# Dispatch of a mixture of experts moved into the pipeline of the attention before it, with indexed rows

## What was changed

The set-up, the attention and the dispatch become one block with one program per engine (`front`). All 54 slots are written out, and each slot also does one pair's share of the dispatch: adapter down and up, norm, gains, distances, the two largest (by `max` and `max_index`), and for each fourth pair the ranks. The masks of the pooling are read from three rows in DRAM by type instead of being computed for every pair. The normed rows go to `h_dram` in token order; the experts' lists hold only the token and its weight, 8 bytes, scattered by GpSimd after it has split the weights. In the experts, SyncE loads a tile's list and GpSimd gathers the rows by it.

```diff
+    LX, LZ, LY, LN, LB, LH, LD, LE = 7, 8, 9, 10, 14, 15, 16, 17
+    LQ, LP = 18, 19
+    END = NPAIR + LP
...
+        def lift(n):
+            pe.wait_ge(R["ot"], pairs(t - LG + 1))
+            pe.wait_ge(R["x1"], pairs(t - LG))
+            pe.wait_ge(Q["ya"], at(n))
+            pe.wait_ge(Q["zt"], at(n + 1))
+            pe.matmul(G[:, 0:D], ohe[:, n * P:(n + 1) * P], parts[:, 0:D], start=True, stop=False, skip_group_check=True)
+            for h in range(2):
+                last = pe.matmul(G[S * h:S * h + S, 0:D], ZT[:, n % 2, h * S:(h + 1) * S], WU[:, n % 4, h, :],
+                                 start=False, stop=True, skip_group_check=True)
+            last.then_inc(Q["y_ps"])
+        def gains(n):
+            pe.wait_ge(R["sub"], pairs(t - LS + 1))
+            pe.wait_ge(Q["h"], at(n))
+            pe.matmul(Spair[:, 512:1024], ohe[:, n * P:(n + 1) * P], parts[:, D:3 * D], start=True, stop=True).then_inc(Q["gb_ps"])
...
         if f1:
             pool(*f1)
+        if has_pair(t - LY):
+            lift(t - LY)
         if has_pair(n_g):
             project_out(n_g)
+        if has_pair(t - LX) or has_pair(t - LH):
+            turn_rows(t - LX, t - LH)
         if fx:
             inner_layer(fx[0])
+        if has_pair(t - LZ):
+            drop(t - LZ)
+        if has_pair(t - LB):
+            gains(t - LB)
+        if has_pair(t - LD):
+            distances(t - LD)
+        if group(t, LQ) is not None:
+            ranks(group(t, LQ))
         if has_pair(n_v):
             values(n_v)
...
+        s_out[0] = split_weights(io, stage, made, pool, up_dram, dn_dram, between)
+        for g in range(NGROUP):
+            pool.wait_ge(Q["idx"], g + 1)
+            pool.wait_ge(Q["weigh"], 3 * g + 3)
+            carry(pool, spare, carried, g)
+            for c in range(2):
+                for s in range(GT):
+                    pool.indirect_dma_start(meta_dram, bass.IndirectOffsetOnAxis(idx[:, g, c, s:s + 1], 0),
+                                            META[:, g * GT + s, c, :], None).then_inc(scattered, 16)
...
     def transposes(pe, i, j):
-        pe.wait_ge(xr_in[j], at(i + (2 - j), 8))
+        pe.wait_ge(xr_in[j], at(i + (2 - j), 16))
         pe.wait_ge(xlo, at(i))
...
+    def rows_in(pool, i, j, q):
+        for s in range(FS):
+            pool.indirect_dma_start(XR[:, j, s, :], None, h_dram, bass.IndirectOffsetOnAxis(XM[:, q, s, 0:1], 0),
+                                    bounds_check=T - 1, oob_is_err=False).then_inc(xr_in[j], 16)
+
+    def pool_slot(pool, i, j, q):
+        i1, c = i + 1, i * 3 + 1
+        if not (isinstance(i, int) and i == NTILE - 1):
+            pool.wait_ge(xm_in[(q + 1) % 4], at(i1 + (4 - (q + 1) % 4), 4))
+            pool.wait_ge(xT_ps, at(i))
+            carry(pool, spare, carried, c)
+            c = c + 1
+            rows_in(pool, i1, 1 - j, (q + 1) % 4)
         pool.wait_ge(sent[1 - j], at(i - 1 + (1 + j), 16))
-        carry(pool, spare, carried, i * 2)
+        carry(pool, spare, carried, c)
         for s in range(FS):
-            pool.indirect_dma_start(Z[:, j, s, :], None, out,
-                                               bass.IndirectOffsetOnAxis(idx[:, j, s:s + 1], 0),
-                                               bounds_check=T - 1, oob_is_err=False).then_inc(z_in[j], 16)
+            pool.indirect_dma_start(Z[:, j, s, :], None, out, bass.IndirectOffsetOnAxis(XM[:, q, s, 0:1], 0),
+                                    bounds_check=T - 1, oob_is_err=False).then_inc(z_in[j], 16)
         pool.wait_ge(yo, at(i1))
-        carry(pool, spare, carried, i * 2 + 1)
+        carry(pool, spare, carried, c + 1)
...
-        row = sp.value_load(entry(0), min_val=0, max_val=SPARE)
-        if waits:
-            n = i - 1
-            sp.wait_ge(xT_ps, at(n))
-            sp.wait_ge(wdone, at(n))
-        sp.dma_start(XR[:, j, :, :], xs_dram[bass.ds(row, FT), :].rearrange("(s p) w -> p s w", p=P)).then_inc(xr_in[j], 16)
+        if not isinstance(i, int) or i + 1 < NTILE:
+            row = sp.value_load(entry(0, i + 1), min_val=0, max_val=SPARE)
+            if not isinstance(i, int) or i >= 3:
+                sp.wait_ge(sent[1 - j], at(i - 3 + (1 + j), 16))
+            meta_in(sp, row, (q + 1) % 4)
```

More of the change, by code:

```diff
@@ L31 @@
 FAR = 1.0e30
[L34 to L47, removed]
+NP_ = 8
+BN = 128
+E = 8
+GT = 4
+NGROUP = NPAIR // GT
+FT = 256
+CAP = T + FT
+NTILE = 2 * T // FT + E - 1
+SPARE = E * CAP
+NOWHERE = 1 << 20
+EPS = 1e-5
+H = 684
+NFULL = H // P
+HR = H - NFULL * P
+NBLK = 2 * NFULL + 1
+NCH = NFULL + 1
+UW = 2 * KD * NBLK * P
+DW = 2 * NCH * D
+LOW = 64
+FS = FT // P
 def at(x, mul=1):
@@ L63, in carry, with pairs, split_weights, load_up @@
     pool.tensor_tensor(spare[:, 1:2], spare[:, 0:1], spare[:, 0:1], ALU.add).then_inc(carried)
-def setup_and_attention(nc, io, sb, made, dram, ps, ident, x1_dram, beside):
+def pairs(x):
+    return min(max(x, 0), NPAIR)
+def split_weights(io, stage, made, pool, up_dram, dn_dram, between):
+    up, dn, upb, dnb, spare = stage
+    carried = made("split_carried")
+    s_in, s_out, s_do = [made(f"split_in{j}") for j in range(2)], made("split_out"), made("split_do")
+    pool.memset(up[:, :, :, NFULL, :], 0.0).then_inc(s_do)
+    pool.wait_ge(s_do, 1)
+    pool.memset(dn[:, :, NCH - 1, :], 0.0).then_inc(s_do)
+    pool.wait_ge(s_do, 2)
+    pool.memset(spare[:, :], 0.0).then_inc(s_do)
+    pool.wait_ge(s_do, 3)
+    NIN, NDO = 7, 4
+    def load_up(e, j, i, name):
+        rows = io[name][bass.ds(e, 1)].rearrange("o (k p) n -> p (o k) n", p=P)
+        if i == 0:
+            pool.dma_start(up[:, j, :, :, :].rearrange("p k b n -> p k (b n)")[:, :, 0:H], rows).then_inc(s_in[j], 16)
+        else:
+            pool.dma_start(up[:, j, :, NFULL + 1:, :].rearrange("p k b n -> p k (b n)"),
+                                      rows[:, :, 0:NFULL * P]).then_inc(s_in[j], 16)
+            pool.dma_start(up[:, j, :, NFULL, 64:64 + HR], rows[:, :, NFULL * P:H]).then_inc(s_in[j], 16)
+    def load_down(e, j):
+        pick = bass.ds(e, 1)
+        w2 = io["L0_ffn_W2"][pick]
+        pool.dma_start(dn[:, j, 0:NFULL, :],
+                                  w2[:, 0:NFULL * P, :].rearrange("o (c p) d -> p (o c) d", p=P)).then_inc(s_in[j], 16)
+        for low in (0, LOW):
+            pool.dma_start(dn[low:low + HR, j, NFULL, :], w2[:, NFULL * P:H, :].rearrange("o p d -> p (o d)")).then_inc(s_in[j], 16)
+        pool.dma_start(dn[HR:HR + 1, j, NFULL, :], io["L0_ffn_b2"][pick, :]).then_inc(s_in[j], 16)
+    def split(e, j, ahead=True):
+        pool.wait_ge(s_in[j], (e + (2 - j)) * (8 * NIN))
+        pool.wait_ge(s_out, e * 32)
+        n, e1 = e * NDO, e + 1
+        carry(pool, spare, carried, e * 2)
+        if ahead:
+            load_up(e1, 1 - j, 0, "L0_ffn_Wg")
+        pool.tensor_copy(upb[:, 0], up[:, j]).then_inc(s_do)
+        if ahead:
+            load_up(e1, 1 - j, 1, "L0_ffn_W1")
+        pool.wait_ge(s_do, n + 4)
+        pool.tensor_tensor(upb[:, 1], up[:, j], upb[:, 0], ALU.subtract).then_inc(s_do)
+        pool.wait_ge(s_do, n + 5)
+        pool.dma_start(up_dram[bass.ds(e, 1)].rearrange("o p w -> p (o w)"),
+                                upb[:, :, :, :, :].rearrange("p a k b n -> p (a k b n)")).then_inc(s_out, 16)
+        carry(pool, spare, carried, e * 2 + 1)
+        pool.tensor_copy(dnb[:, 0], dn[:, j]).then_inc(s_do)
+        if ahead:
+            load_down(e1, 1 - j)
+        pool.wait_ge(s_do, n + 6)
+        pool.tensor_tensor(dnb[:, 1], dn[:, j], dnb[:, 0], ALU.subtract).then_inc(s_do)
+        pool.wait_ge(s_do, n + 7)
+        pool.dma_start(dn_dram[bass.ds(e, 1)].rearrange("o p w -> p (o w)"),
+                                dnb[:, :, :, :].rearrange("p a c d -> p (a c d)")).then_inc(s_out, 16)
+    load_up(0, 0, 0, "L0_ffn_Wg")
+    load_up(0, 0, 1, "L0_ffn_W1")
+    load_down(0, 0)
+    between()
+    for e in range(E):
+        split(e, e % 2, ahead=e + 1 < E)
+    return s_out
@@ new lines, in front @@
+    onehot = sb("onehot", [P, B], BF16)
+    ohe = sb("ohe", [3 * 32, B * S], BF16)
+    cent = sb("cent", [E, D])
+    centT = sb("centT", [P, KD, E])
+    c2 = sb("c2", [E, 1])
+    c2diag = sb("c2diag", [E, E])
+    ones8 = sb("ones8", [E, P])
+    upper = sb("upper", [P, P], BF16)
+    ones = sb("ones", [P, P], BF16)
+    eight = sb("eight", [P, 2, GT, E])
+    rows = sb("bias_rows", [NCH * E, 2, P])
+    spare = sb("route_spare", [P, 2])
+    WD = sb("WD", [P, 4, 2, KD, BN])
+    WU = sb("WU", [P, 4, 2, D])
@@ new lines, in front @@
+    XH = sb("XH", [P, 2, 2, KD, P])
+    ZT = sb("ZT", [BN, 2, P])
+    Y = sb("Y", [P, 2 * GT, D])
+    HN = sb("HN", [P, 2, D])
+    bst = sb("bst", [P, 2, 6])
+    mv = sb("mv", [P, 2 * GT, 2])
+    std = sb("std", [P, GT])
+    rstd = sb("rstd", [P, 2 * GT])
+    sq = sb("sq", [P, D])
+    x2 = sb("x2", [P, GT])
+    d2 = sb("d2", [P, GT, E])
+    m8 = sb("m8", [P, GT, E])
+    i8 = sb("i8", [P, GT, E], U32)
+    s12 = sb("s12", [P, GT, 2])
```

(232 more changed lines are left out.)

1257 lines of the change are left out of this document (434 added, 823 removed).

## What the kernel has to compute

```python
x = x + attn(cond(x, W1, b1, v, itok_B_0_2), Wq, Wk, Wv, Wo, W_down_kv, W_up_k, W_up_v)   # (64, 64, 256)
# cond2: per batch b, p = itok_B_0_6[b]
z = relu(hidden @ down_w[p] + down_b[p]);  y = hidden + z @ up_w[p] + up_b[p]
h = (y - mean(y)) * rsqrt(var(y) + 1e-5) * ln_g[p] + ln_b[p]
# ffn: 4096 tokens, E = 8, D = 256, H = 684
dist = sqrt(max(|h|^2 + |centroid|^2 - 2 h @ centroid.T, 1e-12))
w, sel = top_k(dist, 2);  w = softmax(w)
for e in range(8):
    out += we[:, e] * ((silu(h @ Wg[e] + bg[e]) * (h @ W1[e] + b1[e])) @ W2[e] + b2[e])
return x + out
```

## The kernel as it stood

| | us |
|---|---|
| median of 3 runs | 1071.38 |
| lowest, highest | 1065.66, 1071.52 |
| the profiled execution, its own time | 1064.64 |
| its span | 1063.1 |
| set-up, from 0 to about | 82 |
| attention, about 82 to | 385 |
| dispatch and its tables, about 385 to | 603 |
| experts, about 603 to | 1063.1 |
| TensorE busy from 385 to 455, 455 to 555, 555 to 603 | 53.27, 84.20, 16.58 |

### Its profile

The page is one execution under the profiler, slowest core; times in us unless marked ns, Lnnn a source line. Parts: engine busy times, 40 slices in busy tenths (PEclk is TensorE's granted clock), DMA queues, the critical chain, the costliest instruction groups (busy, mean ns, idle before and its releaser), DMA issues. The chain is left out here.

```text
span 1063.1 us, 23311 instructions
## 1 busy us (share of the span) xinstructions
PE 914.5 (86%) x7552; PEld 736.3 (69%) x7552; DVE 653.0 (61%) x1604; ACT 449.8 (42%) x1139; POOL 416.8 (39%) x465
## 2 busy tenths in 40 slices
PE   2655998899999867899961799999999999999996
PEld 1424777677777756666630688888888888888885
DVE  2687775676778662567774466566656655665663
ACT  1323554355554212344441344454444444454442
POOL 6771177777100000053535134344334343443343
PEclk9857998899999576676855799999999999999998
DMA  2774589888643325676624244532352455227500
GB/s 70 236 229 133 157 251 295 269 274 257 208 119 100 93 81 161 219 240 211 189 105 161 61 146 138 201 98 65 95 191 79 146 178 183 80 63 265 194 26 1
DMA packets 132105, 166.57 MB, mean 157 GB/s; under 512 B 20660, under 2 KB 115886, under 8 KB 128864
## 3 DMA queue, kind: packets, MB, share of 16 engines
q1 hardware_dynamic: 113232, 99.85, 31.0%
q0 software_dynamic: 17696, 60.60, 17.0%
q10 hardware_dynamic: 1136, 5.62, 1.5%
HBM read 173.59 MB, written 51.55 MB: 212 GB/s over the span
## 5 line engine op out<-in xcount | busy, mean ns | idle before, releaser
L1523 PE MATMUL Spair<-rowsT,UP 128*128 128x256 bf16 x1296 | 153.0, 275 | 1.8 <-DVE rowsT L1583 1.5
L1523 PE MATMUL Tpair<-rowsT,UP 128*128 128x256 bf16 x1278 | 149.1, 273 | 0.0
L1523 PEld LDWEIGHTS Spair<-rowsT,UP 128*128 128x128 bf16 x1296 | 127.5, 99 | 17.9 <-DVE rowsT L1583 1.9
L1523 PEld LDWEIGHTS Tpair<-rowsT,UP 128*128 128x128 bf16 x1278 | 125.1, 98 | 14.6
L1537 PE MATMUL F<-DN,innerT 128*128 128x256 bf16 (+2 forms) x663 | 115.1, 274 | 0.0
L1537 PE MATMUL O<-DN,innerT 128*128 128x256 bf16 (+2 forms) x663 | 115.0, 274 | 0.0
L1546 ACT ACTIVATE innerT<-H 128x256 bf16<-128x256 f32 (+1 forms) x234 | 95.8, 409 | 30.8 <-DVE H L1618 29.9
L63 POOL TENSOR_TENSOR expert_spare<-expert_spare 128x1 f32<-128x1 f32 x78 | 18.6, 238 | 221.5 <-DVE Z L1629 156.5
L1577 DVE TENSOR_TENSOR innerT<-H,innerT 128x256 bf16<-128x256 f32 (+1 forms) x234 | 98.1, 419 | 8.0 <-ACT innerT L1546 3.0
L1563 ACT ACTIVATE SIL<-Spair,BT 128x256 f32<-128x256 f32 (+1 forms) x118 | 55.5, 470 | 101.4 <-PE Spair L1523 97.8
L1563 ACT ACTIVATE SIL<-Tpair,BT 128x256 f32<-128x256 f32 (+1 forms) x116 | 54.6, 471 | 102.0 <-PE Tpair L1523 98.6
(11 more groups left out here) (257 smaller groups left out, 1729.4 us busy)
## 6 DMA issues: line engine op xcount, KB each, us to landing
UP<-up_dram SPq DMA_DIRECT2D x39, 1408.0 KB
DN<-dn_dram SPq DMA_DIRECT2D x39, 768.0 KB
up_dram<-up_parts POOLq DMA_DIRECT2D x8, 1408.0 KB, 6.2
rows<-xs_dram SPq DMA_DIRECT2D x39, 260.0 KB, 2.8
qk_dram<-QK SPq DMA_DIRECT2D x64, 128.0 KB, 2.8
WD<-in_L_cond_down_w_dram SPq DMA_DIRECT2D x64, 128.0 KB
WU<-in_L_cond_up_w_dram SPq DMA_DIRECT2D x64, 128.0 KB
QS<-qk_dram SPq DMA_DIRECT2D x48, 128.0 KB, 2.5
```

Of the source, the lines that this page charges most:

```text
L1523: last = pe.matmul(to, UP[:, j, wp, k, b, :], XT[:, xp, k, :], start=(k == 0 and n == 0), stop=(k == KD - 1 and n == 2))
```

## On the chip

Run time went up by 11.6%.

| | before | after |
|---|---|---|
| median, us (10 runs each, same chip) | 1065.44 | 1190.05 |
| lowest, highest | 1061.06, 1085.13 | 1183.90, 1202.02 |
| ratio, 95% interval | | 1.1162, 1.1115 to 1.1208 |
| span of the profile | 1063.1 | 1187.1 |
| first scores, last scores (starts on TensorE) | 65.5, 372.8 | 63.7, 490.0 |

The change makes the kernel 11.6% slower. Of the 124 us between the profiles, 25.7 lie ahead of the experts' first transposes and 98.3 behind.

A forecast was written before the change was run, and what follows sets the result against it. TensorE was taken to set the pace before and in the experts. The front's 65 us saved and the experts' 75 us given back nearly cancel, +10 us: 1080 us predicted, between 1025 and 1135.

The forecast's parts named there:

- 65 us gained ahead of the experts: Set-up, attention and dispatch: fused into one front, they were to take 536 us instead of 603.
- 75 lost in them: Experts: TensorE waiting near 2 us a tile for gathered rows was to give back 75 us over 38 tiles.
- Slower was the likeliest side: Whole kernel: chance 0.46 of slower by over 1%, against 0.34 faster by over 1% and 0.20 within 1%.
- about 2 us too late in each tile: Experts: GpSimd's gathers, in order behind the previous tile's scatter, make TensorE wait near 2 us in a tile.
- rows 9.1 us after a tile's last matmul: Experts: sum 1.0 us, scatter 3.1, two gathers 3.1, landing some 1.9 later; rows stand after 9.1 us.
- 7.5 us of gate and up: Experts: TensorE wants the rows after the next tile's gate and up, 66 of 104 matmuls, about 7.5 us.
- 536 us instead of 603: Front: attention's 303 us plus 128 matmuls, 40 first pairs, 30 drain, 25 tables and first rows, 10 waits.
- 154 us of TensorE's work that it moved: Set-up and dispatch: TensorE's busy time there, at a low clock, was to move into the attention.
- 82 us were to shrink to 40: Set-up: its 82 us stop being a stage, leaving 40 us before the first pairs flow.
- 128 of the dispatch's matmuls: Fused slots: the moved TensorE work was estimated at 4 us for each of 32 pairs, 128 us.
- 30 of drain: End of the fused slots: 30 us for the 13 extra slots of the drain.
- 25 us forecast: End of the front: 25 us for tables and first rows.

## Afterwards

### Why the prediction had the side right and the size wrong

The forecast was 1080 us, between 1025 and 1135, as a difference of two large terms: 65 us gained ahead of the experts, 75 lost in them. Slower was the likeliest side, at 0.46. It came out at 1190. The gain did not come, and the loss was larger.

**The experts: right in its mechanism, short by 23 us.** The forecast said that rows gathered behind the scatter of the tile before reach TensorE about 2 us too late in each tile, 75 us in all. TensorE waited for them in 37 tiles, 75.6 us: that step held. That the sum is met to a microsecond is partly luck. The forecast's own figures, rows 9.1 us after a tile's last matmul and 7.5 us of gate and up, give 1.6 us a tile and 61 in all, rounded up to 2 and 75. In the trace 28 of the gaps have a mean of 1.7 us; the other nine, 2.39 to 4.36 us, bring the sum to 75.6, and eight of these stand where an expert's weights are loaded, which the forecast did not count. It also missed what such gaps do to the clock: after each of the nine the matmuls run first at the lower of the two levels (0.85 us instead of 0.49 for three), and the same matmuls of the experts take 486.9 us of busy time instead of 461.7, 17 of these 25 us in the nine tiles and one other. That the loads lengthen the gaps is read from the trace of the changed kernel; no run took the loads out of it with the gathers at their old place.

The main cause of the slowdown is this place in GpSimd's order: with the two gathers issued a tile earlier, and nothing else changed, the experts took 504.2 us instead of 571.8 (473.5 before), and the kernel 1124.9 instead of 1190.05. So of the 98 us that the experts lost, the place is worth 68, and 30 stay without it. These 68 and 30 cut by runs the same 98 us that the waits and the slower matmuls cut by the trace.

**The 30 us that stay: not in the forecast at all.** It took the loop of Z (scatter, gather, sum) to have room. It had none in the tiles where an expert's weights are reloaded. With the gathers out of the way, nine tiles of 38 still took 13.0 to 16.7 us, because VectorE, which works in order, stood up to 8.1 us at the sum until Z had landed, and the next tile's work behind it. They showed when the rows came by a plain transfer (504.4 us), and when the kernel before got two idle gathers a tile (503.1). Without reloads, every tile after the first took 11.8 us and the experts 470.7. That Z lands late beside the weights is thereby shown. The kernel before reloads its weights too and loses nothing by it; why the kernel with plain rows, whose GpSimd has no gather more than before, does is only argued. There SyncE's list load waits for the last scatter, and both parts of the weights are issued close behind it: in one tile at 827.4 and 828.7 us, beside Z's gathers from 825.6 to 828.0, and Z landed 5.9 us after them. In a tile of the kernel before they were issued at 778.8 and 783.4, with the gathers from 780.1 to 782.7, and Z landed 2.7 us after them. The Trainium skill (DMA: Bandwidth & Descriptors, "Queues, rings and completion order") says that a DMA engine takes turns between its queues packet by packet; by that rule Z's packets would be slowed by the weights' and not stopped. The trace does not settle it: in the first of these tiles Z landed at 833.9 us, and the DMA engines were busy until about 834.6, so turns and a wait for nearly all of the weights look alike.

**The front: 65 us forecast, 26 us lost.** The forecast let the front end at 536 us instead of 603, which is 67 us and not 65. But 603 lies 13 us behind the experts' first transposes of the kernel before, at 589.6; counted from those, it promised about 523, and they came at 615.3. The 154 us of TensorE's work that it moved held 12 us of the experts' own first tile by the same slip. Beside these 13 us, three terms were mis-sized; together they make the 79 us from 536 to 615.3.

- The set-up: 82 us were to shrink to 40. But the 82 held the first pairs too; the first scores came at 65.5 us before and at 63.7 after. Hardly anything was saved (24 us of the error).
- The slots and the drain: 303 us of attention, 128 of the dispatch's matmuls, 10 of waits and 30 of drain make 471; from the first scores to the last ranks it took 513. The part up to the last scores grew by 119 us, from 307 to 426, inside the 138 forecast, but with less done in it: the distances of 14 of the 32 pairs were still to come, because the lag is 19 slots. So the drain was 87 us instead of the 12 of the attention before plus 30, and it runs at a clock of 0.66 as the dispatch did at 0.70. One store of normed rows, issued at 503.1 beside 4.4 MB of the first expert's weights, stopped VectorE for 10.8 us there; that it was these weights was not tested.
- The end: 25 us forecast, 38 measured. GpSimd scatters a group of lists in 10.3 us, the last four groups become ready within 33 us, and its last scatter is issued at 593, 15 us after the last index. Another 14 us pass until the block has ended and 8 until the first list and its rows are there.

Put the other way, fusing the dispatch was to save the gaps of its own stage. From the last scores to the last ranks that stage had kept TensorE busy for 151 of 191 us, so at most 40 us of gaps were to be had, and the fused part had as many: 426 plus 87 us with 433 busy, 80 us of gaps, against 308 plus 191 with 423 busy, 76. The step that fails is the one from "the matmuls move into the attention" to "their price falls", 154 us of them to 128: the busy time of both stages did not fall by 26 us but rose by 10, and the gaps stayed. Nor was their place in the slots the whole price: taking 63 us of these matmuls out of the fused part gave 13 to 22 us. What sets the length of the fused slots is open.

### What to carry to other kernels

When an operand's fetch moves to another engine's queue, follow the ring it now stands in: from the result of one tile through that engine's in-order work back to the operand of a later tile. If the ring is longer than the tile, issue the fetch one tile earlier: here its place cost 68 us, while with the fetches moved ahead the kernel was no slower than without them (1124.9 against 1133.6 us). Before fusing two stages, count the gaps of the stage that is to vanish, since its work does not vanish, and the drain of a pipeline with long lags is a stage too.
